# Stacks of bf16 parts written plane by plane, maxima split by GpSimd, bf16 spread of experts' weights, and another order of loads

## The edit

The change does seven things. The three parts of a chunk are written to the scratch tensor as each is made (`SW` becomes three steps of two transfers), and each is followed by two loads (`SR`), for which the rows of the stack stand in another order. The inputs of chunks 2 and 3 and the position rows of later chunks are asked for behind the first stacks. GpSimd cuts the maxima into two bf16 halves before the transpose (`MS`), the transpose is one bf16 matmul over both, and VectorE copies the result once; the sign moves into the constant rows (now -1). The weights of the experts are cut into three bf16 parts on VectorE, and the 9-row f32 matmul that spreads them over an expert's rows becomes a 128-row bf16 one, with a smaller row to load. The keys of the second block lie elsewhere, so that the key and value projections of early chunks need not wait for the end of the first block. The plan's weights are new, and so is the order that follows from them.

```diff
-QROWS = [(0, 3, 0), (0, 2, 48), (0, 1, 80)]
-KROWS = [(2, 0), (1, 8), (0, 16), (1, 48), (0, 56), (0, 80)]
+GROUPS = [(2, 2, 1, 80), (1, 4, 2, 48), (0, 6, 3, 0)]
...
-TICK = 0.032
-URGENCY = {'A': 1.42, 'B': 1.89, 'PV': 3.32, 'T': 2.81, ...
+TICK = 0.051
+URGENCY = {'A': 1.42, 'B': 1.89, 'PV': 2.79, 'T': 2.87, ...
+BY_CHUNK = {'A': [0, 0, 0, 0], 'B': [0.01, 0, 0, 0], 'PV': [-0.21, 0, 0, 0.09], ...
...
-        step(("SW", k), u, [("DGE", .6)], [("S2R", k)])
...
+        for a, made in enumerate(("S1", "S2", "S2R")):
+            step(("SW", k, a), u, [("DGE", .8)], [(made, k)] + ([("SW", k, a - 1)] if a else []))
+            step(("SR", k, a), u, [("DGE", .75)], [(("SW", k, a), 3.0)] + ([("SR", k, a - 1)] if a else []))
+    stack_asked = [("SR", c, len(GROUPS) - 1) for c in range(NC)]
     for c in range(NC):
-        step(("IN", c), 0, [("DGE", .4)], [("IN", c - 1)] if c else [])
+        held = [("SW", 0, 0)] if c == 2 else [stack_asked[0]] if c > 2 else []
+        step(("IN", c), 0, [("DGE", .4)], ([("IN", c - 1)] if c else []) + held)
...
-        step(("POSR", 0, c), .2 + c, [("DGE", 1.1)], [("ROT", c)] + ([("POSR", 0, c - 1)] if c else []))
+        step(("POSR", 0, c), .2 + c, [("DGE", 1.1)], [("ROT", c)] + ([stack_asked[c - 1]] if c else []))
...
-    step(("DENSE",), .3, [("DGE", .4)], [("ROT", 1)])
+    step(("DENSE",), .3, [("DGE", .4)], [("SW", 1, 2)])
...
-        step(("M", u), 0, [("DVE", .12), ("PE", .11)], [(("A", u, i), .1) for i in range(len(items))], "bank")
-        step(("M2", u), 0, [("DVE", .6), ("DGE", 1.1)], [("M", u)])
+        step(("MS", u), 0, [("DVE", .16), ("Pool", .6)], [(("A", u, i), .1) for i in range(len(items))])
+        step(("M", u), 0, [("PE", .06)], [("MS", u)], "bank")
+        step(("M2", u), 0, [("DVE", .2), ("DGE", 1.1)], [("M", u)])
...
             step(("KP", c, i), 4 + .1 * c, [("PE", mm(512)), ("ACT" if i % 2 else "DVE", .6)],
-                 [("RT", NK - NC + c), end, (("RAW",), 9.0)], "bank")
+                 [("RT", NK - NC + c), (("RAW",), 9.0)] + ([end] if c >= NC // 2 else []), "bank")
...
                 if kind == "SW":
...
+                    load(scr[k, 2 - a:4 + a:1 + 2 * a].rearrange("n p t -> p n t"), parts[:, buf, 0:2, a],
+                         f"part{a}_out{buf}")
+                    load(scr[k, 6 + a], parts[:, buf, 2, a], f"part{a}_out{buf}")
                 if kind == "SR":
...
+                    first, queries, keys, row = GROUPS[a]
+                    load(qst[row:row + queries * HD0, c].rearrange("p h t -> p (h t)"),
+                         rows_of[first * HD0:(first + queries) * HD0], f"stack_in{c}")
+                    load(kst[row:row + keys * HD0, l % 2, c].rearrange("p h t -> p (h t)"),
+                         rows_of[6 * HD0:(6 + keys) * HD0], f"stack_in{c}")
...
+                if kind == "MS":      # GpSimd
...
+                    mx = mxa[:, u % ABUF].rearrange("p h i -> p (h i)")
+                    pool.tensor_scalar(mxs[:, u % ABUF, 0], mx, 1.0, None, ALU.mult).then_inc(s("max_parts"), 1)
+                    pool.wait_ge(s("max_parts"), 2 * n + 1)
+                    pool.tensor_tensor(mxs[:, u % ABUF, 1], mx, mxs[:, u % ABUF, 0], ALU.subtract)\
+                        .then_inc(s("max_parts"), 1)
...
                 if kind == "M":       # TensorE
...
-                    pe.transpose(b[0:GH * TPC, 0:P], mxa[:, u % ABUF].rearrange("p h i -> p (h i)"), ident[:, :])\
-                        .then_inc(s("bank_full"), 1)
+                    pe.transpose(b.bitcast(BF16)[0:2 * GH * TPC, 0:P], mxs[:, u % ABUF].rearrange("p x m -> p (x m)"),
+                                 identb[:, :]).then_inc(s("bank_full"), 1)
...
                 if kind == "M2":      # VectorE
...
-                    dve.tensor_scalar(nm[:, u % ABUF, 0, :], b, -1.0, None, ALU.mult).then_inc(s("nm_high"), 1)
-                    dve.wait_ge(s("nm_high"), u + 1)
-                    dve.scalar_tensor_tensor(out=nm[:, u % ABUF, 1, :], in0=b, scalar=-1.0, in1=nm[:, u % ABUF, 0, :],
-                                             op0=ALU.mult, op1=ALU.subtract).then_inc(free(step), 1)
+                    dve.tensor_copy(nm[:, u % ABUF, :], b).then_inc(free(step), 1)
...
                 if kind == "UP":
...
-                    pe.matmul(score1[j % 2][:, BANK + CW:BANK + 2 * CW], moe(j)[0:KFULL, 3 * P:4 * P], wtt,
+                    pe.matmul(score1[j % 2][:, BANK + CW:BANK + 2 * CW], moe(j)[:, 3 * P:].bitcast(BF16), wtt[:, :],
                               start=True, stop=True).then_inc(s("up_full"), 1)
```

More of the change, by code:

```diff
@@ L39 @@
 NEG = -1.0e30
-QROWS = [(0, 3, 0), (0, 2, 48), (0, 1, 80)]
-KROWS = [(2, 0), (1, 8), (0, 16), (1, 48), (0, 56), (0, 80)]
+GROUPS = [(2, 2, 1, 80), (1, 4, 2, 48), (0, 6, 3, 0)]
 PROWS = [(0, 24, 24), (24, 16, 64), (40, 10, 88)]
-STACK_LOADS = 2 * len(QROWS) - 1 + len(KROWS)
+STACK_LOADS = 2 * len(GROUPS)
 KDOT = 96
@@ L62 @@
 KFULL = NE + 1
+MOE_ROW = 3 * P + P // 2
 LORA_R, LORA_D, LORA_U = 4, 100, 50
@@ L77 @@
 PBUF = 4
-N_ROUTE = 24
+N_ROUTE = 29
 ROUTE_PARTS = 3
@@ L103, in a_items, with chunk_of @@
     return out
-TICK = 0.032
-URGENCY = {'A': 1.42, 'B': 1.89, 'PV': 3.32, 'T': 2.81, 'E': 0.46, 'M': 2.54, 'M2': 1.07, 'S': 1.49, 'EX': 2.51, 'TP': 2.42, 'CV': 1.6, 'XA': 1.05, 'XT': 2.7, 'UP': 2.24, 'DN': 0.52, 'ROUTE': 2.68, 'WT': 1.97, 'Y': 0.29}
-FIRST = 0.96
+TICK = 0.051
+URGENCY = {'A': 1.42, 'B': 1.89, 'PV': 2.79, 'T': 2.87, 'E': 0.46, 'M': 4.1, 'M2': 1.07, 'S': 0.56, 'EX': 2.51, 'TP': 2.42, 'CV': 2.67, 'XA': 2.91, 'XT': 2.64, 'UP': 2.24, 'DN': 0.39, 'ROUTE': 1.58, 'WT': 1.97, 'Y': 0.82}
+FIRST = 0.461
 FIRST_STEPS = ("N1", "L1", "Q", "KV", "S1T", "S1", "S1R", "S2", "S2R", "SW", "SR")
-HEAD_START = {'T': 0.12, 'X': 0.45, 'O': 0.07, 'N2': 0.55, 'L2': 0.42, 'F1': 0.6, 'F2': 0.17, 'N1': 0.38, 'L1': 0.07, 'KV': 0.09, 'M': 0.29, 'E': 1.01, 'S': -0.36, 'EX': 0.3, 'CV': -0.2, 'XA': 0.08, 'XT': -0.33, 'UP': 0.03, 'DN': -0.19, 'ROUTE': -0.75, 'WT': -0.06, 'Y': -0.85}
+HEAD_START = {'T': 0.49, 'X': 0.47, 'O': 0.08, 'N2': 0.71, 'L2': 0.37, 'F1': 0.57, 'F2': 0.17, 'N1': 0.42, 'L1': 1.16, 'KV': 0.09, 'M': 0.18, 'E': 0.49, 'S': -0.36, 'EX': 0.21, 'CV': -0.06, 'XA': 0.31, 'XT': -0.3, 'UP': 0.11, 'DN': -0.19, 'ROUTE': -0.85, 'WT': 0.05, 'Y': -0.85}
+BY_CHUNK = {'A': [0, 0, 0, 0], 'B': [0.01, 0, 0, 0], 'PV': [-0.21, 0, 0, 0.09], 'M': [0, 0, 0, 0], 'T': [0, 0, 0, 0], 'Q': [-0.0, 0.21, 0.39, 0], 'N1': [0, 0, 0.21, 0], 'F1': [0, 0.01, 0, 0], 'O': [0, 0.09, 0, 0]}
+STACK_IN = 5.0
+ROW_IN = 1.92
+HOLD = 0.2
+ENDED = 0.6
+AHEAD_A = 6
+def chunk_of(name):
+    return name[1] // NG % NC if name[0] in ("A", "B", "PV", "M", "T") else name[1] % NC
 TILED = {"PV": 1, "S": 2, "CV": 3}
@@ L141, in key @@
     def key(name, t):
+        if name[0] in BY_CHUNK:
+            t -= BY_CHUNK[name[0]][chunk_of(name)]
         t -= HEAD_START.get(name[0], 0.0) + (FIRST if name[1:2] == (0,) and name[0] in FIRST_STEPS else 0.0)
@@ L161, in in_order @@
             t = free[engine] = t + time
-            t += .2
+            t += HOLD
             if ring and i and parts[i - 1][0] == "PE":
@@ L165, in in_order @@
         if ring and parts[-1][0] == "PE":
-            held[ring].append(t + 1.0)
+            held[ring].append(t + ENDED)
         placed[name] = t
@@ L242, in make_plan @@
             if i == 0:
-                deps += [(("SR", k, len(QROWS) - 1), 2.4)]
+                deps += [(("SR", k, len(GROUPS) - 1), STACK_IN)]
                 if g == 0 and l < 2:
@@ L338, in make_plan @@
             deps.append((("ML", j), 3.0))
-        step(("UP", j), 3, [("PE", 1.3), ("ACT", .3), ("DVE", .85)], deps)
+        step(("UP", j), 3, [("PE", 1.0), ("ACT", .3), ("DVE", .85)], deps)
         step(("DN", j), 2, [("PE", .43)], [("UP", j), ("EX", NP1 - 1, 0)] + ([("DN", j - 1)] if j else []))
@@ L366 @@
 EXPS = nth("B")
-COMBINED = {u: i for i, u in enumerate(s[1] for s in PLAN if s[0] == "M" and UNITS[s[1]][1] * TPC * P >= BANK)}
-SPLIT1, SPLIT2 = nth("S1"), nth("S2")
+COMBINED = {u: i for i, u in enumerate(s[1] for s in PLAN if s[0] == "MS" and UNITS[s[1]][1] * TPC * P >= BANK)}
+SPLIT1, SPLIT2, MSTEP = nth("S1"), nth("S2"), nth("MS")
 STATS = nth("SX", "AX", "O", "F2")
@@ L432, in build @@
         mxb = sb("mxb", [P, ABUF, GH, TPC])
-        nm = sb("nm", [GH * TPC, ABUF, 2, P], BF16)
+        mxs = sb("mxs", [P, ABUF, 2, GH * TPC], BF16)
+        nm = sb("nm", [2 * GH * TPC, ABUF, P], BF16)
         rz = sb("rz", [P, ABUF, TPC, GH])
@@ L452, in build @@
         ctx1t = f32_of(0, 0, 2 * S).rearrange("p (n s t) -> p n s t", n=NP1, s=SLOTS)
[L453 to L456, removed]
+        pt = [f32_of(u, at, S) for u, at in ((0, 2 * S), (1, 4 * S), (1, 5 * S), (1, 6 * S))]
+        wr = f32_of(1, 7 * S, 9 * SLOTS * NE).rearrange("p (k t e) -> p k t e", k=9, t=SLOTS)
+        ctx1 = f32_of(1, 7 * S + 9 * SLOTS * NE, 2 * CW).rearrange("p (u s t) -> p u s t", u=2, s=SLOTS)
```

(75 more changed lines are left out.)

18 lines of the change are left out of this document (6 added, 12 removed).

## What the kernel has to compute

```python
# x: 2 x 1024 x 128, f32
xn = layernorm(x)
x = x + L0_attn(xn) + L0_ffn(xn)
#   L0_attn: 4 layers, 16 heads of 8; scores = q.k + rel_shift((q+u).r), causal softmax, then
#            a gelu MLP 128 -> 512 -> 128; layernorms with weights; residuals
#   L0_ffn:  xn @ W.T + b + xn @ (up_aux @ lora_up @ lora_down @ down_aux).T
xn = layernorm(x)
return x + L1_attn(xn) + L1_ffn(xn)
#   L1_attn: 16 heads of 64, causal softmax
#   L1_ffn:  8 experts of 176, the top 2 weighted by a normalized softmax of the gate,
#            and a shared expert of 352; every expert is computed and weighted (0 if not chosen)
```

## Where the time went without the edit

| | before |
|---|---|
| time, median of 3 (lowest to highest) | 899.78 us (899.53 to 900.48) |
| profiled execution: its time, and the span of its slowest core | 901.34 us, 899.6 us |
| TensorE matmuls busy | 805.8 us (90%) |
| VectorE, ScalarE, GpSimd busy | 605.1, 500.9, 119.7 us |
| TensorE busy, 0 to 30 and 30 to 60 us | 12.76 and 12.48 us, granted clock 0.80 and 0.67 |
| TensorE busy, 200 to 300 us | 95.20 us, granted clock 1.00 |
| TensorE busy, 860 to 900 us | 35.85 us, granted clock 1.00 |

### Its profile

One profiled execution on the slowest core, in us unless ns is written; L12 is line 12 of the kernel. 1 busy time (PEld: TensorE's weight loads), 2 busy tenths in 40 slices (PEclk: granted clock), 3 DMA queues, 4 the chain that ended last, 5 costly groups with the idle time before them and its releaser, 6 DMA issues.

```text
span 899.6 us, 19064 instructions; the slowest of 8 cores (893.8 to 899.6 us)
## 1 busy us (share of the span) xinstructions
PE 805.8 (90%) x7464; PEld 525.1 (58%) x7464; DVE 605.1 (67%) x1492; ACT 500.9 (56%) x729; POOL 119.7 (13%) x166
## 2 busy tenths in 40 slices
PE   2569899899998899999999799999999999799998
PEld 1446556456665565666656356666645667455676
DVE  5457777687777678777778867777888433465532
ACT  2116447366666476666766366567646763555722
POOL 3312012112012122111222102012000010000000
PEclk8569989899999999999999989999999999899999
DMA  8655231700310415031143400320400201000020
GB/s 184 131 104 113 52 82 32 125 5 2 82 49 2 81 45 105 13 72 25 35 80 77 84 1 2 81 95 3 80 2 2 83 1 59 1 1 2 12 71 18
DMA packets 34584, 47.08 MB, mean 52 GB/s; under 512 B 5914, under 2 KB 28592, under 8 KB 31536
## 3 DMA queue, kind: packets, MB, share of 16 engines
q1 hardware_dynamic: 34496, 45.87, 23.5%
HBM read 36.02 MB, written 9.57 MB: 51 GB/s over the span
## 4 chain that ended last, share of the span: by engine, by line
PE 68%; DVE 14%; DMA 6%; ACT 5%; issue 4%; SPq 2%; POOL 1%; DVEq 0%; ACTq 0%; POOLq 0%
PE ctxb L1028 12%; PE scores L1006 12%; PE bank L975 10%; PE bank L1066 3%; DVE mxa L1327 3%; DVE mxb L1327 3%; PE scores L1057 3%; DMA qst<-nm 3%; PE bank L984 2%; PE scores L1012 2%; PE bank L947 2%; PE scores L1170 2%; DMA scr<-parts 2%; SPq L625 2%; PE bank L1194 2%
## 5 line engine op out<-in xcount | busy, mean ns | idle before, releaser
L821 ACT ACTIVATE prob<-scores 128x1024 f32<-128x1024 f32 x320 | 287.9, 939 | 177.2 <-PE scores L1006 105.5
L1327 DVE TENSOR_REDUCE mxa<-bank 128x1 f32<-128x512 f32 (+3 forms) x352 | 209.0, 634 | 65.9 <-PE bank L984 64.9
L975 PE MATMUL bank<-kst,qst 96*128 96x512 bf16 (+1 forms) x640 | 194.0, 349 | 16.7 <-DVE nm L1345 6.5
L1006 PE MATMUL scores<-qst,kst 98*128 98x256 bf16 (+1 forms) x1280 | 193.0, 267 | 11.8 <-DMA qst<-nm 10.2
L1327 DVE TENSOR_REDUCE mxb<-bank 128x1 f32<-128x512 f32 x256 | 165.0, 681 | 36.1 <-PE bank L975 35.1
L1028 PE MATMUL ctxb<-prob,vst 128*9 128x256 f32 (+1 forms) x2560 | 154.5, 362 | 0.0
L1006 PEld LDWEIGHTS scores<-qst,kst 98*128 98x128 bf16 x1280 | 120.7, 100 | 49.8 <-DMA qst<-nm 11.7
L975 PEld LDWEIGHTS bank<-kst,qst 96*128 96x128 bf16 x640 | 61.9, 100 | 73.4 <-issue 18.4
L984 PE MATMUL bank<-identb,bmask 128*128 128x128 bf16 x512 | 100.9, 225 | 0.0
L1028 PEld LDWEIGHTS ctxb<-prob,vst 128*9 128x9 f32 x2560 | 55.1, 90 | 70.1 <-issue 27.3
L1012 PE MATMUL scores<-bmask,identb 128*128 128x256 bf16 x256 | 67.5, 277 | 0.0
(11 more groups left out here) (188 smaller groups left out, 1067.6 us busy)
## 6 DMA issues: line engine op xcount, KB each, us to landing
scr<-parts SPq DMA_DIRECT2D x16, 576.0 KB, 3.6
qst<-scr SPq DMA_DIRECT2D x16, 384.0 KB
kst<-scr SPq DMA_DIRECT2D x96, 64.0 KB
qst<-scr SPq DMA_DIRECT2D x32, 128.0 KB
wall<-in_moe SPq DMA_DIRECT2D x14, 256.0 KB, 2.7
wall<-in_wall SPq DMA_DIRECT2D x4, 576.0 KB, 5.2
qst<-scr SPq DMA_DIRECT2D x32, 64.0 KB
qst<-nm SPq DMA_DIRECT2D x128, 2.0 KB
```

Of the source, the lines that this page charges most:

```text
L821: act.activation(prob[:, e % PBUF, :, 0:w], scores[n % 2][:, :, 0:w], ACT.Exp, scale=SCALE0).then_inc(s("scores_free"), 1)
L975: mm = pe.matmul(out[:, 0:whole].rearrange("p (j t) -> p j t", t=CW), queries, kst[0:KDOT, l % 2, k0 // CW:(k0 + whole) // CW, head, :], s ...
L1006: mm = pe.matmul(scores[n % 2][:, r, 0:w], kst[0:KMAX, l % 2, st // TPC, g * GH + r, st % TPC * P:(st % TPC + 1) * P], qst[0:KMAX, c, g * ...
L1327: ins = dve.tensor_reduce(out, bank_of(step)[:, 0:n * w].rearrange("p (h t) -> p h t", h=n), AX_X, ALU.max)
```

## A guess before measuring

TensorE was taken to set the pace mid-kernel, and the stacking of queries and keys the first 60 us. Gains of 11 + 9 + 4.5 less 3 us make 21.5 us, so 878 us, range 866 to 893.

## On the chip

Change in run time: -2.3%.

The changed kernel takes 878.48 and 878.93 us in its two undisturbed runs, against a median of 899.65 us for the kernel before on the same chip: the ratio is 0.977, with an interval of 0.9745 to 0.9794, or about 21 us less.

The account below looks back on a forecast made before the run.

Parts of the forecast that it names:

- the start: First chunk's stacking of queries and keys: writing each plane once made, with larger loads behind, gains 11 of 22 us.
- the transposes: Transposes of the maxima on TensorE: 0.20 us in f32, two bf16 matmuls 0.11 us; 64 units save 9 us.
- the spread of experts' weights: Tail, TensorE 90% busy: matmul of 256 f32 columns, 0.43 us, becomes about 0.11 us in bf16; fourteen save 4.5 us.
- 2 us for GpSimd: Two added GpSimd operations per unit, from 0.23 us each: hidden except in the first chunks, charged at 2 us.
- later stacks are mostly hidden: Stacks of queries and keys after the start: claimed mostly hidden, with no gain counted beyond the start's 11 us.
- 1 us for the order: New waits in the shifted order of instructions: charged as a loss of 1 us.
- The strongest way to the other side: GpSimd's in-order queue delays maxima, TensorE stands 0.5 us at each of 64 transposes: 32 us, about 910 us; slower 0.08.

## Looking back

### Why the time came out as forecast, though several steps did not

The forecast was 878 us, from 11 us at the start, 9 us on the transposes and 4.5 us on the spread of experts' weights, less 3 us; the kernel took 879 us. The sum held by luck, because two errors cancelled: the three parts, forecast at 24.5 us less 2 us for GpSimd, were worth 42 us, and the rest of the change, forecast at a loss of 1 us, lost 21 us.

**Main cause.** With this order of instructions three parts are worth 42 us together: the stacks written plane by plane, the maxima split by GpSimd, and the bf16 spread of the experts' weights (all three put back: 1.0234 of the kernel before, against 0.977). The rest of the change costs 21 us on the old parts. The largest part is that each plane of queries and keys is written as soon as it is made: with the writes alone held until the last plane was there, 21.5 us came back, and with the stacks wholly as before 24 us. These times hold what follows from the waits: about 8 us more of TensorE's clock were not granted with the writes held than in the changed kernel, and up to that much of the 21.5 us may have come by way of the clock.

**The start: 11 us forecast, and "later stacks are mostly hidden". The second half failed.** The first stack did come earlier, 32.7 us against 40.6 us for the first scores. But the scores of the exponent began at 67.0 us instead of 60.2 us, as the new order sends the rows of maxima of six units together from 61.33 us, two of which need the second chunk's stack (TensorE waits 7.47 us for it). With the old stacks put back, 10.2 us were lost by the end of the first layer, which is the forecast's size; another 13.3 us were lost in the third and fourth layers. A stack of a later layer can be on the chain: split, write and load stood there for 19 us with the writes held.

**The transposes: 9 us forecast through TensorE. The size held, the mechanism failed.** I read the f32 transpose's price, 0.20 us, off one piece of the chain of waits, which runs from one modelled end to the next; in the timeline the matmul behind that transpose starts 0.11 us after it, and the bf16 transpose takes 0.15 us to the next. The bf16 transpose therefore saves TensorE nothing. With the maxima put back as they were, 11 us came back all the same. VectorE's two dependent operations (35.1 us in all) had become one (12.6 us), and TensorE's waits for them had fallen from 12.8 to 3.7 us, which accounts for 9.1 us of the 11 us. The forecast had left VectorE out. The Trainium skill, "TensorE: Matmul & The Clock Gate", Terms, says that on trn2 the matmul's transpose mode is four times faster for f32. The trace agrees in direction, with a factor of about two per column: the f32 transpose of 128 columns takes 0.11 us, and the f32 matmul of 256 columns 0.43 us.

**The spread: 4.5 us forecast, 8.4 us measured. The term was mis-sized.** I priced the 9-row f32 matmul by its columns, 0.43 us. That figure came by luck: the 0.85 us that I halved as two matmuls are the two records of one, at a granted clock of 0.50, and at full clock one takes 0.43 us. In the tail it starts 0.10 us later than its predecessor's columns ask and takes 0.62 us, so that the change to 128 rows of bf16 saves 0.61 us in each of 14 chunks. With the old spread put back alone 8.4 us came back, 8.7 us of the 9.4 us in the traces behind the first of these matmuls. The Trainium skill, "TensorEngine Tiling (Array Packing)", Key Properties, says that a change of tiling mode drains TensorE. The trace agrees, if a matmul of 9 rows runs in another mode than one of 128: 0.29 us per matmul are not its columns; no run tried 128 rows of f32.

**The costs: 2 us for GpSimd, 1 us for the order.** TensorE waited for GpSimd for 2.6 us, six times, all told, and all in the first chunks: the step held. The order was much under-priced: with the three parts as before, the order and what else is left of the change cost 21 us against the kernel before, not 1 us. The new parts under the plan's old weights took 1.0262 of the kernel before, 44 us more than under the new; but up to 41 us of that can be TensorE's granted clock (61 us not granted over the span, against 20 us), so it doesn't show how well the new order suits the new parts. The strongest way to the other side, 0.5 us of waiting at each of the 64 units, did not come about.

**Open.** How much of the gain comes by way of TensorE's clock was not separated: about 32 us of it were not granted over the span in the kernel before and 20 us in the changed one, so up to 12 us of the 21 us. What the early writes themselves are worth, and what the requests that would stand behind a waiting write in the same queue, was not separated either. What of the 21 us that the rest of the change costs lies in the plan's weights, in the loads held back and in the earlier projections of keys and values was not run. For the loads there is only the trace: with the old stacks, the loads held and the new order, the first scores start at 38.7 us against 40.6 us.

### What to carry to other kernels

Write a result out piece by piece as it is made when its round trip through memory stands in front of the next stage, and look at every stage for that chain, not at the first alone. Take the price of a matmul from the time between two starts, at several places and at a known clock, and count what the other engines must do with its output. Where a host-made order is fitted to the durations, a part's worth is measured for that order only: undo parts with the order kept, and don't credit the order or a part by itself with the whole. Compare the granted clock too before a difference is put down to the order.

### What was not expected of the hardware

- Between bf16 matmuls of scores, a bf16 transpose of 16 columns of maxima costs TensorE more than the f32 one of 8: 0.15 us to the next and a start 0.13 us late (0.09 us in the median), against 0.11 us and no late start.
- A f32 matmul of 9 rows by 256 columns costs 0.72 us between matmuls of 128 rows (0.10 us late, then 0.62 us), one of 128 rows 0.43 us.
- The granted clock differed with the plan's weights alone: with the plan's old weights it was 0.66 from 90 to 120 us and 0.87 from 420 to 580 us (slowest core), where the changed kernel was granted 1.00. The busy time of the stretch before does not tell it: from 60 to 90 us TensorE was busy for 27.68 of 30 us in the kernel before and for 24.06 us in the changed one, and then got 0.81 and 1.00. What made it fall was not looked for.
